# A gathered in two column halves around W's second part, with a shorter warm-up

### What is the reference?

```python
# x (8, 512, 2048) f32, ids (8,), A (64, 2048, 16), B (64, 16, 2048)
B_req, A_req = B[ids], A[ids]
Bx   = einsum('bni,bri->bnr', x, B_req)
cond = einsum('bnr,bor->bno', Bx, A_req)             # rank-16 adapter of each batch element
result = einsum('bnd,od->bno', cond, W_base) + b_base
probs  = softmax(einsum('bnd,ed->bne', cond, W_gate))
route  = top 2 of 8 experts, weights renormalised
h      = einsum('bnd,erd->bner', cond, A_experts)
return x + result + einsum('bner,eor->bno', h * route, B_experts)
```

### Which lines change?

The eight gathers bring only chunks 0 to 7 of A (64 KB each) at first, over the same three queues. GpSimd reads all eight ids, issues its two first halves, waits for the first element's first half, and then issues all eight second halves itself; SyncE sends W's second part after the same wait, as before. VectorE copies strip 2 and ScalarE strip 3 only when all second halves have landed, and ScalarE issues its small constant loads between its two copies. The warm-up is four matmuls of 512 columns and one of 256 instead of seven of 512.

```diff
--- before.py
+++ after.py
@@ -33,8 +33,10 @@
 B_SLOTS = 2
 Z_SLOTS = 3
 SP_STORES = 4
-WARM_UP = 7
+WARM_UP = 4
 SP_GATHERS, ACT_GATHERS, POOL_GATHERS = (0, 1, 2), (3, 4, 5), (6, 7)
+
+FIRST_HALF, SECOND_HALF = slice(0, CH // 2), slice(CH // 2, CH)
 
 
 def place(b):
@@ -177,6 +179,7 @@
         a_loaded = sem("a_loaded")
         a_first = sem("a_first")
         a_pooled = sem("a_pooled")
+        a_later = sem("a_later")
         be_loaded = sem("be_loaded")
         eg_loaded = sem("eg_loaded")
         consts_loaded = sem("consts_loaded")
@@ -228,9 +231,9 @@
                                                                  min_val=0, max_val=A.shape[0] - 1)
             return zip(batches, values)
 
-        def gather_a(eng, b, index, loaded):
+        def gather_a(eng, b, index, columns, loaded):
             p = place(b)
-            eng.dma_start(a_raw[:, p:p + 1, :, :], A[bass.ds(index, 1)].rearrange("a p c r -> p a c r")).then_inc(loaded, 16)
+            eng.dma_start(a_raw[:, p:p + 1, columns, :], A[bass.ds(index, 1), :, columns].rearrange("a p c r -> p a c r")).then_inc(loaded, 16)
 
         def pack_a(first, end, copy):
             part = slice(first, end)
@@ -254,7 +257,7 @@
             load_w(0, 0)
             sp.wait_ge(ids_loaded, 16)
             for b, index in load_ids(sp, SP_GATHERS):
-                gather_a(sp, b, index, a_first if b == SP_GATHERS[0] else a_loaded)
+                gather_a(sp, b, index, FIRST_HALF, a_first if b == SP_GATHERS[0] else a_loaded)
 
             sp.wait_ge(a_first, 16)
             for s in range(1, QUARTERS):
@@ -334,8 +337,13 @@
         @block.gpsimd
         def _(pool):
             pool.wait_ge(ids_loaded, 16)
-            for b, index in load_ids(pool, POOL_GATHERS):
-                gather_a(pool, b, index, a_pooled)
+            number = dict(load_ids(pool, range(BATCH)))
+            for b in POOL_GATHERS:
+                gather_a(pool, b, number[b], FIRST_HALF, a_pooled)
+
+            pool.wait_ge(a_first, 16)
+            for b in range(BATCH):
+                gather_a(pool, b, number[b], SECOND_HALF, a_later)
 
             pool.wait_ge(consts_loaded, 16 * N_CONSTS)
 
@@ -371,7 +379,7 @@
         def _(act):
             act.wait_ge(ids_loaded, 16)
             for b, index in load_ids(act, ACT_GATHERS):
-                gather_a(act, b, index, a_loaded)
+                gather_a(act, b, index, FIRST_HALF, a_loaded)
 
             act.wait_ge(warm_ready, 1)
             act.activation(warm_act[:, :], z_sb[:, 0, 0, 0:1], ACT.Copy)
@@ -379,9 +387,10 @@
             act.wait_ge(a_first, 16)
             act.wait_ge(a_loaded, 16 * (BATCH - len(POOL_GATHERS) - 1))
             act.wait_ge(a_pooled, 16 * len(POOL_GATHERS))
-            for s in (1, 3):
+            def pack(s):
                 pack_a(s * QC, (s + 1) * QC, lambda o, i: act.activation(o, i, ACT.Copy)).then_inc(a_act, 1)
 
+            pack(1)
             act.dma_start(spread_sb, spread).then_inc(consts_loaded, 16)
             act.dma_start(block8_sb, block8).then_inc(consts_loaded, 16)
             act.dma_start(ident_sb[:, :], ident).then_inc(ident_loaded, 16)
@@ -389,6 +398,8 @@
             act.dma_start(fold_raw[0:PARTS * QUAD, :, :], fold).then_inc(consts_loaded, 16)
             act.dma_start(fold_raw[PARTS * QUAD:P, :, :], fold[0:QUAD]).then_inc(consts_loaded, 16)
             act.dma_start(bias_sb[:, :], bias).then_inc(consts_loaded, 16)
+            act.wait_ge(a_later, 16 * BATCH)
+            pack(3)
 
             def high_g(q):
                 act.wait_ge(w_used, (q + 1) * QUARTERS)
@@ -469,6 +480,7 @@
             dve.wait_ge(a_pooled, 16 * len(POOL_GATHERS))
             pack_a(0, 1, dve.tensor_copy).then_inc(a_dve, 1)
             pack_a(1, QC, dve.tensor_copy).then_inc(a_dve, 1)
+            dve.wait_ge(a_later, 16 * BATCH)
             pack_a(2 * QC, 3 * QC, dve.tensor_copy).then_inc(a_dve, 1)
             dve.wait_ge(consts_loaded, 16 * N_CONSTS)
 
@@ -602,6 +614,7 @@
             warm = z_sb[:, :, :, :].rearrange("p t e r -> p (t e r)")
             for n in range(WARM_UP):
                 pe.matmul(out_ps[0][:, :], warm[:, 0:P], warm, start=True, stop=True)
+            pe.matmul(out_ps[0][:, half(0)], warm[:, 0:P], warm[:, half(0)], start=True, stop=True)
 
             def multiply_w(q, s):
                 if q >= 2 and s == 0:
```

### What does the profiler show before the change?

How to read it: one execution, slowest core, us unless ns; L and a number is a source line. 1 busy time by engine, 2 the same in 40 slices (tenths; PEclk the granted TensorE clock), 3 DMA queues, 4 the chain that set the end, 5 groups by cost and what they waited for, 6 DMA issues and landing times.

```text
span 242.4 us, 2953 instructions
## 1 busy us (share of the span) xinstructions
PE 235.0 (97%) x1139; PEld 101.5 (42%) x1139; DVE 127.9 (53%) x260; ACT 35.1 (14%) x68; POOL 22.2 (9%) x48
## 2 busy tenths in 40 slices
PE   7999999999999999999999999899989999999993
PEld 3444653434543443444344433343334254354441
DVE  0100070200655364394783971985298479569984
ACT  1300002312200400102300104300430010010000
POOL 2000020010011000100020030012000201101000
PEclk9999999999999999999999999999999999999999
DMA  5999999999999999998999999987979985824996
GB/s 200 405 409 420 408 426 414 426 414 422 418 419 425 425 419 420 428 383 312 345 346 425 425 425 430 403 354 285 369 270 342 358 338 219 364 115 174 396 383 260
DMA packets 15680, 88.57 MB, mean 365 GB/s; under 512 B 2162, under 2 KB 4594, under 8 KB 5682
## 3 DMA queue, kind: packets, MB, share of 16 engines
q1 hardware_dynamic: 10226, 58.14, 60.3%
q0 software_dynamic: 4128, 29.62, 29.7%
q10 hardware_dynamic: 1312, 0.62, 0.9%
HBM read 54.82 MB, written 33.55 MB: 365 GB/s over the span
## 4 chain that ended last, share of the span: by engine, by line
PE 97%; DVE 1%; ACT 0%; DVEq 0%; issue 0%
PE out_ps L678 32%; PE g_ps L618 23%; PE g_ps L678 14%; PE bx_ps L647 12%; PE out_ps L604 4%; PE out_ps L633 3%; PE tok_ps L655 3%; PE out_ps L628 2%; PE tok_ps L693 2%; PE bx_ps L661 1%; ACT m_sb L408 0%; PE g_ps L633 0%; DVE x_sb L567 0%; PE g_ps L628 0%; PE tok_ps L701 0%; DVE z_sb L466 0%
## 5 line engine op out<-in xcount | busy, mean ns | idle before, releaser
L678 PE MATMUL out_ps<-zt_sb,m_sb 128*128 128x512 f32 x176 | 82.2, 599 | 1.7 <-ACT m_sb L408 1.7
L567 DVE SCALAR_TENSOR_TENSOR x_sb<-out_ps,bias_sb,x_sb 128x512 f32<-128x512 f32 x78 | 56.8, 747 | 20.4 <-PE out_ps L678 15.9
L618 PE MATMUL g_ps<-m_sb,a_sb 128*128 128x512 f32 x128 | 57.0, 595 | 0.0
L678 PEld LDWEIGHTS out_ps<-zt_sb,m_sb 128*128 128x128 f32 x176 | 32.2, 190 | 42.9 <-issue 35.9
L678 PE MATMUL g_ps<-zt_sb,m_sb 128*128 128x512 f32 x78 | 37.4, 595 | 0.0
L618 PEld LDWEIGHTS g_ps<-m_sb,a_sb 128*128 128x128 f32 x128 | 23.7, 190 | 28.0 <-issue 27.7
L567 DVE SCALAR_TENSOR_TENSOR x_sb<-g_ps,bias_sb,x_sb 128x512 f32<-128x512 f32 x33 | 24.3, 747 | 9.4 <-PE g_ps L678 7.1
L647 PE MATMUL bx_ps<-x_sb,b_sb 128*32 128x512 f32 x224 | 26.0, 595 | 0.0
L365 POOL DMA_DIRECT2D out<-x_sb x24 | 12.8, 532 | 104.5 <-DVE x_sb L567 104.5
L678 PEld LDWEIGHTS g_ps<-zt_sb,m_sb 128*128 128x128 f32 x78 | 14.6, 190 | 17.2 <-issue 15.1
L408 ACT ACTIVATE m_sb<-out_ps 128x512 f32<-128x512 f32 x28 | 14.5, 603 | 19.6 <-PE out_ps L633 19.6
(11 more groups left out here) (83 smaller groups left out, 102.5 us busy)
## 6 DMA issues: line engine op xcount, KB each, us to landing
x_sb<-xT SPq DMA_DIRECT2D x28, 1024.0 KB, 13.5
out<-x_sb POOLq DMA_DIRECT2D x24, 1024.0 KB, 9.2
m_sb<-WT SPq DMA_DIRECT2D x16, 1024.0 KB, 11.8
out<-x_sb SPq DMA_DIRECT2D x7, 512.0 KB, 2.9
m_sb<-xT SPq DMA_DIRECT2D x3, 1024.0 KB, 13.5
out<-m_sb POOLq DMA_DIRECT2D x3, 1024.0 KB, 8.2
m_sb<-EgT SPq DMA_DIRECT2D x1, 1088.0 KB, 12.0
be_sb<-BeT SPq DMA_DIRECT2D x1, 1024.0 KB, 10.3
```

Source lines behind the costliest of these rows:

```text
L567: dve.scalar_tensor_tensor(out=x, in0=out_bank[OUT_BANK[n]][:, :], scalar=bias_sb[:, c:c + 1], in1=x, op0=ALU.add, op1=ALU.add).then_inc(o ...
L618: mm = pe.matmul(g_ps[q % 2][:, :], a_sb[:, c, :, :].rearrange("p b r -> p (b r)"), w_ring[:, s, i, :], start=(c == 0), stop=(c == CH - 1))
L678: pe.matmul(out_bank[OUT_BANK[n]][:, :], m_sb[:, b // STRIPS, c // QC, b % STRIPS, (c % QC) * P:(c % QC + 1) * P], zt_sb[:, b % Z_SLOTS, : ...
```

### How long did it take before?

| what | value |
| --- | --- |
| median of three runs | 243.81 us (243.67 to 244.37) |
| the profiled execution, its own time | 244.06 us |
| span of its profile | 242.4 us |
| TensorE matmul busy | 235.0 us, 97% of the span |
| TensorE's share of the chain that ended last | 97% |
| VectorE / ScalarE / GpSimd busy | 127.9 / 35.1 / 22.2 us |
| moved by DMA | 88.57 MB, mean 365 GB/s |

### What did the forecast say?

The prediction took TensorE to bound the kernel: 1.4 us gained from fewer bytes before the first copy, less perhaps 0.4 us, starts the W matmuls 1.0 us earlier, giving 242.9 us, range 241.8 to 244.2 us.

### What happened to the run time?

Change in run time: +1.3%.

The changed kernel takes 247.73 us (median of four runs, 246.61 to 248.47); the kernel before took 243.88 us beside it. The ratio is 1.0126, with a 95% interval of 1.0072 to 1.0181: slower by 1.3%. The quotient of these two medians, 1.0158, lies inside that interval. The profiled execution took 248.43 us, near the upper end of the four; its span is 246.7 us, 4.3 us more than the span before. TensorE's share of the chain that ended last fell from 97% to 92%; DMA has 3% of it now.

The account below looks back on a forecast made before the run.

Parts of the forecast that it names:

- TensorE bounds the kernel: Whole kernel: TensorE is busy nearly all the time; its only releaser after the start is ScalarE, 1.7 us in all.
- a start 1.0 us earlier takes 1.0 us off the kernel: First W matmul: begins near 9.2 us instead of 10.25 us, and later loads should carry the shift.
- the sentence on the other side: W's fifth part or A's second halves: small rows and shared engines delay either by 2 us, TensorE stalls; 244.9 us.
- 0.5 MB less ahead of the first copy: A's first halves before VectorE's first copy: 0.5 MB less at 365 GB/s gains 1.4 us.
- smaller rows and GpSimd's six more id loads: A's gathers: these cost perhaps 0.4 us together, so the first halves are complete near 8.5 us.
- the warm-up and A's last gather set the start before almost together: Start before: last gather lands at 9.45 us, warm-up runs until the W matmuls begin at 10.25 us.
- W's fifth part would cap the gain: Next W ring turn: lands near 22.7 us, needed at 22.9 us; slack falls from 1.3 to 0.2 us, capping larger gains.
- the shorter warm-up ends near 8.1 us: TensorE's warm-up: six slow, two fast and two half passes end near 8.1 us, so the gathers decide the start.

### Why was the prediction wrong?

The main cause: the second halves of A, which the forecast counted at nothing, were in only at 19.3 us (19.6 us in a second profile of the same kernel), and the first pass, which makes G's first column quarter, cannot end without them. Strip 2 (chunks 8 to 11 of the sixteen) is copied from them, and from its first use to ScalarE's read of that quarter TensorE needed 7.14 us at full clock. In the second profile TensorE began at 10.56 us, stood waiting for strip 2 and used it from 20.15 us on; the quarter was read at 27.29 us instead of 24.18 us, 3.1 us later, and the kernel lost 2.4 us (246.59 us against 244.15 us). The chain that ended last runs through the second halves there:

```profile
11.21 8.34 DMA m_sb<-A
20.15 10.54 PE g_ps L631 x24
```

In the first profile it runs through the last of the first halves, copied at 12.20 us, and the stretch at 1.2 GHz that followed, and the quarter was read at 28.97 us. Without that stretch it could hardly have been read before 27.0 us (an estimate: strip 2's copy began at 19.31 us, in the second profile its first use came 0.57 us after that, and 7.14 us follow). An earlier start does not help: with GpSimd reading only its own two ids before its first halves TensorE began at 8.57 us, and the kernel was 1.9% slower than before.

GpSimd issued the second halves one after another, from 6.91 to 11.58 us, while W streamed; a pass that started at 9.2 us would have wanted them near 16 us. Sending them earlier did not help either: ahead of W, on the other two queues, they made TensorE wait 3.3 us for W, and the ratio was 1.0134. Behind both lies the split. Eight gathers of 128 KB in rows of 1,024 bytes became sixteen of 64 KB in rows of 512 bytes, and the DMA engines, which must bring A and W for the first pass at the same time, moved 2.0 MB instead of 2.7 MB between 5 and 12 us. With nothing but the split put into the kernel before, the ratio was already 1.0064 (246.15 us against 244.55 us); the changed kernel's was 1.0126 and, the second time, 1.0103. With the number of gathers alone doubled the same seven microseconds moved 1.88 MB (ratio 1.0050), with the rows alone halved 2.11 MB (1.0021, not clear of the noise).

A part of the fallen rate can be read in the DMA view of one microsecond, 6 to 7 us, when gathers are in flight (queue: packets, MB, share of 16 engines; q10 is ScalarE's queue, q1 SyncE's, q0 GpSimd's). The kernel before:

```profile
DMA packets 316, 0.38 MB, mean 381 GB/s; under 512 B 40, under 2 KB 284, under 8 KB 316
...
q10 hardware_dynamic: 164, 0.15, 43.4%
q0 software_dynamic: 45, 0.13, 35.0%
q1 hardware_dynamic: 107, 0.10, 28.9%
```

The changed kernel:

```profile
DMA packets 395, 0.19 MB, mean 189 GB/s; under 512 B 40, under 2 KB 393, under 8 KB 395
...
q10 hardware_dynamic: 219, 0.10, 41.0%
q1 hardware_dynamic: 174, 0.08, 34.4%
q0 software_dynamic: 2, 0.01, 4.1%
```

Two things are seen. A packet on ScalarE's queue took 16 x 0.434 / 164 = 42 ns of an engine before and 16 x 0.410 / 219 = 30 ns after, for half the bytes (means over all its packets, a tenth of which have four bytes; the trace has a median of 46 ns for a 1,024-byte packet and 27 ns for a 512-byte one). And all queues together kept the engines busy for 80% of that microsecond, where before they kept them full: GpSimd's first halves, issued 1.44 us later than before, had hardly begun to flow (2 packets on q0, 45 before), and W's second part, issued at 6.29 us, not at all. With GpSimd reading only its own two ids first, its queue flowed in time, and the same microsecond reads:

```profile
DMA packets 501, 0.30 MB, mean 297 GB/s; under 512 B 69, under 2 KB 480, under 8 KB 501
```

So of the 0.19 MB that this microsecond lost, by these profiles 0.11 MB go with GpSimd's late issue and the other 0.08 MB with the halved gathers. Another 0.39 MB were lost from 7 to 9 us, where W's second part began to flow slowly; why it did is not shown. A gather took 0.46 to 0.61 us to issue, whole or half (three in 1.38 us on SyncE either way). Engines that are not kept full are seen also where the second halves went ahead of W on two queues; there the stretch of 8 to 9 us reads:

```profile
DMA packets 391, 0.18 MB, mean 180 GB/s; under 512 B 39, under 2 KB 391, under 8 KB 391
...
q10 hardware_dynamic: 206, 0.10, 35.7%
q1 hardware_dynamic: 185, 0.08, 33.1%
```

The engines were 69% busy at 0.18 MB per us, and seven half gathers issued in 4.05 us on SyncE and seven in 4.59 us on ScalarE ask for no more than 0.21 MB per us (an estimate, 64 KB each over those times). The Trainium skill says in "DMA: Bandwidth & Descriptors", section "Issuing engines are not separate DMA queues", that DMAs of several engines interleave on the same 16 DMA engines, and that issuing from several saves only the time to issue, which is usually small beside the DMA. The interleaving agrees with what follows; the time to issue was not small here: SyncE and ScalarE took 0.46 and 0.50 us to issue a half gather that landed 2.2 to 3.0 us after its issue, and doubling the number of gathers alone, with the rows as long as before, gave a ratio of 1.0050.

Why the place mattered too: the DMA view of 13 to 17 us of the changed kernel, when W and the second halves were both under way.

```profile
q1 hardware_dynamic: 163, 1.20, 76.1%
q0 software_dynamic: 164, 0.34, 26.5%
```

GpSimd's queue (q0) moved 0.34 MB in 4 us against 1.20 MB of SyncE's (q1). In the kernel before, SyncE's moved 1.59 MB in the same stretch. The Trainium skill, "DMA: Bandwidth & Descriptors", section "Queues, rings and completion order", says that each DMA engine goes round the queues that have work, a whole packet from one before it switches. By that rule two queues that always have work get packet for packet, and the one with the shorter packets gets the smaller part of the bytes. The trace agrees, if its packets are those of the page: 164 to 163 packets, and 0.34 to 1.20 MB. GpSimd's were not the 512-byte rows: 83 of them have 4,096 bytes and 81 four bytes, while 147 of SyncE's have W's 8,192.

Point by point:

- That TensorE bounds the kernel: right. That what acts is the start of its first W matmul, so that a start 1.0 us earlier takes 1.0 us off the kernel: this is the step that failed. It gave the second halves no term in the sum, as if they would always be there in time. A first pass that starts early can still starve: with GpSimd reading only its own two ids before its first halves, the start was at 8.57 us, earlier than the 9.2 us forecast, and the kernel was 1.9% slower, with 3.8 us of waiting for the second halves.
- The second halves had a price of 2 us only in the sentence on the other side. 244.9 us was too little: in the second profile they put the first quarter's read at 27.29 us, 3.1 us later than before and 4.1 us later than a start 1.0 us earlier would have had it.
- 1.4 us were to be gained from 0.5 MB less ahead of the first copy, and "against it stand smaller rows and GpSimd's six more id loads", "together perhaps 0.4 us": the start itself was mis-sized here. The id reads alone moved GpSimd's issue by 1.44 us (4.09 to 5.53), and its last first half then met W's second part and took 5.9 us to land (3.8 us in the second profile) instead of 2.4 us with W held back. The copy began at 12.20 us (10.18 us in the second profile), not at 8.5 us.
- That the warm-up and A's last gather set the start before almost together: right. With the warm-up alone shortened the start came at 9.76 us instead of 10.25, 0.38 us after A's first copy began.
- That W's fifth part would cap the gain: not reached in the changed kernel, where that part was never waited for. With W's second part held back, TensorE did wait for W, 2.1 us in three waits.
- That the shorter warm-up ends near 8.1 us: near enough (8.5 us), and harmless. Alone it gave a ratio of 1.0015, inside its uncertainty; with the long warm-up put back into the changed kernel the loss stayed.
- The lower clock was not in the forecast. In the profiled execution TensorE was idle for 4.1 us, and the granted clock of 10 to 20 us was 0.66 where it had been 1.00; the pass took 2.47 us longer. After 2.46 us of idling, in the kernel with only the warm-up shortened, it did not fall. Where it fell behind the wait for strip 2 (with GpSimd reading two ids first), the 7.14 us from there to the read of G became 8.74 us. But it is not the main cause: with W's second part held back it stayed at 1.00 through the pass, and the ratio was still 1.0104.

What was not shown: that the 0.4 to 0.6% beyond the split alone is clear of the noise, and how it divides between W's streaming and the lower clock, which differed between executions; and why W's second part began slowly.

### What carries over to other kernels?

When the first stage needs two streams, price the whole of both up to the end of that stage: sending a part later only moves the wait if the engines that carry both are the limit. Splitting a gather halves its bytes but not its time to issue, and its shorter rows cost more per byte; here the split alone cost 0.6% of the kernel. A late transfer put on another queue beside a stream of long rows can arrive much later than its size says: the last second half, 64 KB, landed 8.2 us after its issue.

### What did the runs show of the hardware?

- Reading six more ids on GpSimd took 1.44 us, about 0.24 us each.
- A gather of 64 KB took as long to issue as one of 128 KB: 1.38 us for three on SyncE, 1.22 us for two on GpSimd, either way. The shape counted, though: three of 128 KB in rows of 512 bytes took SyncE 2.30 us, and six of 64 KB over 64 partitions 4.08 us.
- A packet of 512 bytes took 27 ns of a DMA engine and one of 1,024 bytes 46 ns (medians between 6 and 7 us). GpSimd's queue carried A in packets of 4,096 bytes, with rows of 1,024 and of 512 bytes alike.
- TensorE's clock fell to 1.2 GHz after some waits and not after others: after 4.1, 3.8, 3.3 and 2.1 us in the profiles of the changed kernel and its variants, not after 2.5 us with the short warm-up alone, nor after 1.5 and 1.2 us with W's second part held back.
